# Recommender network on 8 cores: weight tiles kept in a ring of columns, brought in transfers of 2048 columns

### Which function is being tuned?

```python
x0 = concat([u, it, num_vec, cat_vec])            # 1024 x 2624, f32; lookups, and 13 numeric features times num_W
x = x0
for i in range(4):                                # Wc: 4 x 2624 x 2624
    x = x0 * (x @ Wc[i] + bc[i]) + x
h = relu(x0 @ W0 + b0)                            # W0: 2624 x 1024
for i in range(3):                                # Wh: 3 x 1024 x 1024
    h = relu(h @ Wh[i] + bh[i])
out = sigmoid(concat([x, h]) @ Wf + bf)
```

### Which lines change?

The 7 slots of `raw` and `w_lo` become one ring of 18432 columns. Tiles are packed one behind the other; one that no longer fits opens the next round at column 0. Up to the first tile of N3 a round is cut into transfers of 2048 columns, so that one transfer can hold the end of a tile and the start of the next (the last of a round is 1024 to 3071 columns); the tiles of N3, H1b, H2a, H2b and L3 keep the transfers they had. A transfer waits until TensorE has finished the last tile that lies under any of its columns, and ScalarE waits for every transfer that covers the piece it copies. `w_hi`, the pieces of ScalarE and VectorE and TensorE's products stay.

```diff
-RAW, HEADS = 7, 4
+HEADS, ROW, RING = 4, 2048, 9 * 2048
+N_SEMS = 24
...
+    _size = len(_ph.tiles[_t]) * _ph.width(_t)
+    if _at + _size > RING:
+        _at = 0
+        ROUNDS.append([])
+    START.append(_at)
+    ROUNDS[-1].append(len(START) - 1)
+    _at += _size
...
+TRANSFERS = []
+for _r, _tiles in enumerate(ROUNDS):
+    _free = [i for i in _tiles if TILES[i][0].name not in ("N3", "H1b", "H2a", "H2b", "L3")]
+    _size = end_of(_free[-1]) if _free else 0
+    _ends = list(range(ROW, _size - ROW // 2, ROW)) + [_size] if _size else [0]
+    for i in _tiles:
+        if i not in _free:
+            ph, t = TILES[i]
+            _ends += [START[i] + b for _, b in ph.transfers(t)]
+    TRANSFERS += [(_r, a, b) for a, b in zip([0] + _ends, _ends) if b > a]
+
+def covering(i, a, b):
+    r = [r for r, tiles in enumerate(ROUNDS) if i in tiles][0]
+    return [k for k, (q, c, d) in enumerate(TRANSFERS) if q == r and c < START[i] + b and d > START[i] + a]
+
+def overwritten(k):
+    r, c, d = TRANSFERS[k]
+    return max((i for tiles in ROUNDS[:r] for i in tiles if START[i] < d and end_of(i) > c), default=None)
...
-        raw = sb("raw", [P, RAW, SLOT])
+        raw = sb("raw", [P, RING])
...
-            for i, (ph, t) in enumerate(TILES):
+            for k, (_, c0, c1) in enumerate(TRANSFERS):
+                now = begins_with(k)
...
-                if i >= RAW:
-                    sp.wait_ge(s_pe, pe_after(i - RAW))
+                if overwritten(k) is not None:
+                    sp.wait_ge(s_pe, pe_after(overwritten(k)))
...
-                for a, b in ph.transfers(t):
-                    src = stream[AT_STREAM[i] + P * a:AT_STREAM[i] + P * b].rearrange("(p c) -> p c", p=P)
-                    sp.dma_start(slot(raw, i, a, b), src).then_inc(loaded(i, a)[0], 16)
+                src = stream[at_stream:at_stream + P * (c1 - c0)].rearrange("(p c) -> p c", p=P)
+                sp.dma_start(raw[:, c0:c1], src).then_inc(landed(k)[0], 16)
+                at_stream += P * (c1 - c0)
...
-                    act.wait_ge(*loaded(i, a))
-                    nc.scalar.copy(slot(w_hi, i, a, b), slot(raw, i, a, b)).then_inc(s_hi, 1)
+                    for k in covering(i, a, b):
+                        if k > waited:
+                            act.wait_ge(*landed(k))
+                            waited = k
+                    nc.scalar.copy(w_hi[:, i % HEADS, a:b], in_ring(raw, i, a, b)).then_inc(s_hi, 1)
```

More of the change, by code:

```diff
@@ L139 @@
         TILES.append((PH[_name], _t))
-PIECES_BEFORE, PE_BEFORE, AT_STREAM = [0], [0], [0]
+PIECES_BEFORE, PE_BEFORE, START, ROUNDS = [0], [0], [], [[]]
+_at = 0
 for _ph, _t in TILES:
@@ L144, with end_of, begins_with @@
     PE_BEFORE.append(PE_BEFORE[-1] + (_ph.spans[_t][1] - _ph.spans[_t][0] if _ph.closes(_t) else 1))
-    AT_STREAM.append(AT_STREAM[-1] + P * len(_ph.tiles[_t]) * _ph.width(_t))
-IN_LOADS = [i for i, (_ph, _t) in enumerate(TILES) if len(_ph.transfers(_t)) > 1]
+    _size = len(_ph.tiles[_t]) * _ph.width(_t)
+    if _at + _size > RING:
+        _at = 0
+        ROUNDS.append([])
+    START.append(_at)
+    ROUNDS[-1].append(len(START) - 1)
+    _at += _size
+def end_of(i):
+    ph, t = TILES[i]
+    return START[i] + len(ph.tiles[t]) * ph.width(t)
+TRANSFERS = []
[5 more added lines that the diff above has]
+        if i not in _free:
+            ph, t = TILES[i]
+            _ends += [START[i] + b for _, b in ph.transfers(t)]
[6 more added lines that the diff above has]
+    return max((i for tiles in ROUNDS[:r] for i in tiles if START[i] < d and end_of(i) > c), default=None)
+def begins_with(k):
+    r, c, d = TRANSFERS[k]
+    return [i for i in ROUNDS[r] if c <= START[i] < d]
 BIAS_ROW0, _row = {}, 0
@@ L240, in sem @@
             return ctx.enter_context(nc.semaphore(name))
-        raw = sb("raw", [P, RAW, SLOT])
-        w_lo = nc.alloc_sbuf_tensor_at("w_lo", [P, RAW, SLOT], f32r, offset=nc.sbuf_base - RAW * SLOT * 4)
+        raw = sb("raw", [P, RING])
+        w_lo = nc.alloc_sbuf_tensor_at("w_lo", [P, RING], f32r, offset=nc.sbuf_base - RING * 4)
         w_hi = sb("w_hi", [P, HEADS, SLOT], f32r)
@@ L283, in build @@
         s_gather = [sem(f"s_gather{q}") for q in range(len(N_GATHERS))]
-        s_raw = [sem(f"s_raw{r}") for r in range(RAW)]
-        s_load = {(i, n): sem(f"s_load{i}_{n}") for i in IN_LOADS
-                  for n in range(len(TILES[i][0].transfers(TILES[i][1])))}
+        s_raw = [sem(f"s_raw{r}") for r in range(N_SEMS)]
         s_hi, s_lo, s_pe = sem("s_hi"), sem("s_lo"), sem("s_pe")
@@ L297, in build, with in_ring, landed @@
         block = ctx.enter_context(nc.Block())
[L299 to L307, removed]
+        def in_ring(buf, i, a, b):
+            return buf[:, START[i] + a:START[i] + b]
+        def landed(k):
+            return s_raw[k % N_SEMS], 16 * (k // N_SEMS + 1)
         def stationary(kind):
@@ L314, in _ @@
             sp.dma_start(small[:], small_in).then_inc(s_small, 16)
-            for i, (ph, t) in enumerate(TILES):
-                if i == SP_BIAS_OUT:
+            at_stream = 0
+            for k, (_, c0, c1) in enumerate(TRANSFERS):
+                now = begins_with(k)
+                if SP_BIAS_OUT in now:
                     sp.wait_ge(s_bias_split, 2)
@@ L320, in _ @@
                                      b[0:N_BIAS_ROWS].bitcast(f32)).then_inc(s_bias_out, 16)
-                if i == SP_FW_BIAS:
+                if SP_FW_BIAS in now:
                     sp.wait_ge(s_bias_out, 32)
@@ L325, in _ @@
                         sp.dma_start(fw[FW_ROWS:P, 0:n].bitcast(f32), bias_dram[:, r0:r0 + n]).then_inc(s_fw_bias, 16)
-                if i == SP_ROWS:
+                if SP_ROWS in now:
                     for name, p0, n, w in (("L1", L1_AT, N_CROSS, XB), ("L2", L2_AT, N_CROSS, XB), ("H", H_AT, N_HB, BANK)):
@@ L332, in _ @@
                                          ).then_inc(s_rows, 16)
-                if i >= RAW:
-                    sp.wait_ge(s_pe, pe_after(i - RAW))
-                if i == SP_L3_BIAS:
+                if overwritten(k) is not None:
+                    sp.wait_ge(s_pe, pe_after(overwritten(k)))
+                if SP_L3_BIAS in now:
                     r0 = BIAS_ROW0["L3"] * P
@@ L444, in _ @@
                     act.wait_ge(s_pe, pe_after(i - HEADS))
+                waited = -1
                 for n, (a, b) in enumerate(ph.splits(t)):
@@ L562, in _ @@
                     dve.wait_ge(s_hi, PIECES_BEFORE[i] + n + 1)
-                    nc.vector.tensor_tensor(slot(w_lo, i, a, b), slot(raw, i, a, b), slot(w_hi, i, a, b),
+                    nc.vector.tensor_tensor(in_ring(w_lo, i, a, b), in_ring(raw, i, a, b), w_hi[:, i % HEADS, a:b],
                                             ALU.subtract).then_inc(s_lo, 1)
@@ L668, in rest_products_of @@
                     pe.wait_ge(s_lo, piece_with(i, c, off))
-                    mm = product(i, c, operands(ph)[0], pos, w_lo[:, i % RAW], off, stop=ends)
+                    mm = product(i, c, operands(ph)[0], pos, in_ring(w_lo, i, 0, end_of(i) - START[i]), off, stop=ends)
                     if ends:
@@ L681, in rest_products @@
                         pe.wait_ge(s_lo, piece_with(i, c, off))
-                        mm = product(i, c, hi, pos, w_lo[:, i % RAW], off, stop=ph.closes(t) and j == len(slabs) - 1)
+                        mm = product(i, c, hi, pos, in_ring(w_lo, i, 0, end_of(i) - START[i]), off, stop=ph.closes(t) and j == len(slabs) - 1)
                 mm.then_inc(s_pe, 1)
@@ L762, in _ @@
                             a, n = off + ph.at[c], ph.chunks[c]
-                            pe.wait_ge(*loaded(i, off + ph.at[ph.spans[t][0]]))
-                            mm = nc.tensor.matmul(ps[:, c, 0:n], y_plain[:, pos - DIRECT_AT, :], raw[:, i % RAW, a:a + n],
+                            for k in covering(i, j * ph.width(t), (j + 1) * ph.width(t)):
+                                pe.wait_ge(*landed(k))
+                            mm = nc.tensor.matmul(ps[:, c, 0:n], y_plain[:, pos - DIRECT_AT, :], in_ring(raw, i, a, a + n),
                                                   start=False, stop=False)
@@ L789, in _ @@
                                 product(i, c, lo, pos, heads, off)
-                            mm = product(i, c, hi, pos, w_lo[:, i % RAW], off, stop=(j == len(slabs) - 1))
+                            mm = product(i, c, hi, pos, in_ring(w_lo, i, 0, end_of(i) - START[i]), off, stop=(j == len(slabs) - 1))
                         mm.then_inc(s_pe, 1)
@@ L836 @@
     weights = {"wc": v["Wc"], "w0": v["W0"][None], "wh": v["Wh"], "w3t": w3t}
-    blocks = []
+    laid = []
     for ph, t in TILES:
@@ L849 @@
                                   axis=1)
-        blocks += [tile[:, a:b].reshape(-1) for a, b in ph.transfers(t)]
-    stream = np.concatenate(blocks)
+        laid.append(tile)
+    rounds = [np.concatenate([laid[i] for i in tiles], axis=1) for tiles in ROUNDS]
```

(1 more changed line is left out.)

### What did one profiled run look like?

One profiled execution on the slowest core, in us unless ns is written; L12 is line 12 of the kernel. 1 busy time (PEld: TensorE's weight loads), 2 busy tenths in 40 slices (PEclk: granted clock), 3 DMA queues, 4 the chain that ended last, 5 costly groups with the idle time before them and its releaser, 6 DMA issues.

```text
span 421.7 us, 4567 instructions; the slowest of 8 cores (417.9 to 421.7 us)
## 1 busy us (share of the span) xinstructions
PE 383.6 (91%) x1806; PEld 323.4 (77%) x1806; DVE 331.5 (79%) x241; ACT 274.1 (65%) x227; POOL 52.2 (12%) x37
## 2 busy tenths in 40 slices
PE   0777579999989999999998999999999898999997
PEld 0455258889868998999986998998987665888876
DVE  1577768678787897788997697797888798799796
ACT  2666556566564864868866565965776776676663
POOL 3888830000000000101110000200000000000000
PEclk9999779999998999999998999999999996999999
DMA  8999999999999999999999999999999999999990
GB/s 213 327 307 319 254 350 338 333 347 334 347 335 334 344 328 336 341 329 340 336 346 334 331 341 343 338 336 336 326 353 337 335 321 345 326 318 325 336 319 9
DMA packets 20446, 135.45 MB, mean 321 GB/s; under 512 B 2645, under 2 KB 3046, under 8 KB 9286
## 3 DMA queue, kind: packets, MB, share of 16 engines
q1 hardware_dynamic: 19502, 134.19, 95.1%
q0 software_dynamic: 896, 0.92, 1.4%
q10 hardware_dynamic: 28, 0.05, 0.0%
HBM read 135.03 MB, written 0.13 MB: 321 GB/s over the span
## 4 chain that ended last, share of the span: by engine, by line
PE 61%; DMA 29%; DVE 4%; ACT 3%; issue 1%; SPq 1%; ACTq 0%; DVEq 0%
PE ps L642 57%; DMA raw<-stream 29%; DVE w_lo L563 4%; ACT w_hi L449 3%; PE ps L593 1%; PE ps L600 1%; DVE x L491 1%; SPq L341 0%; PE ps L614 0%; PE ps L704 0%; PE ps L764 0%; PE ps L697 0%; DVE x L508 0%; PE ps L820 0%; SPq L314 0%
## 5 line engine op out<-in xcount | busy, mean ns | idle before, releaser
L563 DVE TENSOR_TENSOR w_lo<-raw,w_hi 128x2624 fp32r<-128x2624 f32 (+9 forms) x150 | 291.9, 1976 | 72.8 <-ACT w_hi L449 69.5
L449 ACT CAST w_hi<-raw 128x2624 fp32r<-128x2624 f32 (+9 forms) x150 | 243.0, 1645 | 97.1 <-DMA raw<-stream 94.4
L642 PE MATMUL ps<-w_hi,xT_hi 128*128 128x438 f32 (+3 forms) x252 | 60.6, 375 | 1.7 <-ACT w_hi L449 1.7
L642 PE MATMUL ps<-w_hi,xT_lo 128*128 128x438 f32 (+3 forms) x252 | 59.2, 369 | 0.0
L642 PE MATMUL ps<-w_lo,xT_hi 128*128 128x438 f32 (+3 forms) x252 | 58.2, 364 | 0.0
L642 PE MATMUL ps<-w_hi,x0T_hi 128*128 128x512 f32 (+4 forms) x194 | 57.2, 372 | 0.1
L642 PE MATMUL ps<-w_hi,x0T_lo 128*128 128x512 f32 (+4 forms) x194 | 56.3, 367 | 0.0
L642 PE MATMUL ps<-w_lo,x0T_hi 128*128 128x512 f32 (+4 forms) x194 | 51.1, 375 | 2.9 <-DVE w_lo L563 2.8
L642 PEld LDWEIGHTS ps<-w_hi,xT_hi 128*128 128x128 f32 (+1 forms) x252 | 45.8, 192 | 6.6 <-issue 4.0
L642 PEld LDWEIGHTS ps<-w_hi,xT_lo 128*128 128x128 f32 (+1 forms) x252 | 48.0, 195 | 2.9
L642 PEld LDWEIGHTS ps<-w_lo,xT_hi 128*128 128x128 f32 (+1 forms) x252 | 46.1, 189 | 4.2 <-DVE w_lo L563 1.5
(11 more groups left out here) (73 smaller groups left out, 185.9 us busy)
## 6 DMA issues: line engine op xcount, KB each, us to landing
raw<-stream SPq DMA_DIRECT2D x60, 1312.0 KB, 18.7
raw<-stream SPq DMA_DIRECT2D x23, 1024.0 KB, 16.6
raw<-stream SPq DMA_DIRECT2D x28, 512.0 KB, 16.7
raw<-stream SPq DMA_DIRECT2D x4, 1280.0 KB
raw<-stream SPq DMA_DIRECT2D x3, 656.0 KB
raw<-stream SPq DMA_DIRECT2D x2, 867.0 KB, 13.4
raw<-stream SPq DMA_DIRECT2D x6, 289.0 KB, 15.6
raw<-stream SPq DMA_DIRECT2D x2, 704.0 KB, 16.0
```

Of the source, the lines that this page charges most:

```text
L449: nc.scalar.copy(slot(w_hi, i, a, b), slot(raw, i, a, b)).then_inc(s_hi, 1)
L563: nc.vector.tensor_tensor(slot(w_lo, i, a, b), slot(raw, i, a, b), slot(w_hi, i, a, b), ALU.subtract).then_inc(s_lo, 1)
L642: return nc.tensor.matmul(ps[:, ph.bank0 + c, 0:n], st[where, pos, :], moving[where, a:a + n], start=start, stop=stop, skip_group_check=ph ...
```

### What were the times without the change?

| | |
|---|---|
| time, median of 3 (lowest to highest) | 420.61 us (420.2 to 420.93) |
| profiled execution: its own time / span of its slowest core | 423.5 us / 421.7 us |
| spans of the 8 cores | 417.9 to 421.7 us |
| TensorE matmul / weight load busy | 383.6 us (91%) / 323.4 us (77%) |
| VectorE / ScalarE busy | 331.5 us (79%) / 274.1 us (65%) |
| DMA moved | 135.45 MB in 20446 packets, mean 321 GB/s |
| ScalarE's copy waits for a transfer | 94.4 us in 80 waits |

### What was predicted before the run?

The prediction took DMA and TensorE to bound the kernel closely together. It added 0.6 us for shorter rows, 0.4 us for tiles whole later and 0 for lost depth to 420.6 us, giving 421.6 us, range 417.0 to 425.5.

### Faster or slower?

The edit cost 0.75% of the run time.

The changed kernel takes 423.39 us (median of 11 runs, 422.45 to 427.46) against 420.58 us (11 runs, 419.95 to 422.02) beside it: 2.8 us more, a ratio of 1.0075, 95% interval 1.006 to 1.0091. Slower, inside the range given, but near three times the 1.0 us of the sum.

The account below looks back on a forecast made before the run.

Parts of the forecast that it names:

- Where the limit lies: Whole kernel: DMA engines (share 0.99 to 1.00) and TensorE (busy nearly throughout the two long middle stretches) bound it closely together.
- The depth: Transfers queued ahead in the ring: about one transfer less, 1.05 MB or 3.1 us, but the queue stays filled: 0.
- The length of a row: About 100 MB of the stream: rows of 8192 bytes, not 10496, cost 1.2 us, half of it showing: +0.6 us.
- Tiles that become whole later: Tiles in the ring: whole up to 3.1 us later, less evenly, felt by TensorE in a few places: +0.4 us.
- The other side: Stream where it is the limit: rows of 8192 bytes move 1 to 2% faster, gaining 2.5 us: 418.1 us; faster 0.32.

### Why the direction was right and the size was not

The main cause of the 2.8 us (ratio 1.0075) is that the DMA engines run dry once, at the turn from the second to the third cross layer (L1 to L2, with the two tiles of H0a between them): 4.4 us on the slowest core of the profiled run. The ring holds only 14016 columns ahead of TensorE there, where the slots held 18368, while TensorE completes no tile for 10.1 us. With a ring wider by 128 columns, in which one more tile fits into that round (16640 columns), the share stays at 0.97 to 1.01 and the time is that of before (ratio 0.9996, interval 0.9962 to 1.003). With the kernel before unchanged but for seven transfers issued later at that place (13120 columns), the time is 0.86% above before (interval 0.51 to 1.2%). Both results point to the stock at the turn: with more of it the loss went away, and with less of it alone a loss came. Two limits stay. The wider ring also moves where later rounds end, and the later transfers were measured with cores at a granted clock near 0.91, where the idle stretch was 8.5 us.

- Where the limit lies: the prediction said that DMA and TensorE bound the kernel closely together. That fits: on the slowest core 4.4 us went without transfers, and the median rose by 2.8 us. How the one became the other was not followed.
- The depth, and this is the step that failed: it said that the ring takes away about one transfer, 1.05 MB, and that against 16.6 to 18.7 us from issue to landing the queue stays filled, "0". Both halves were taken as means over the stream. The loss of depth changes from tile to tile: at the turn it is 4352 columns, 2.2 MB, because the unused end of a round (2528 columns) comes on top of the unissued piece between a transfer's edge and a tile's (1888). And the wait that the stock must bridge is longest there: 10.1 us on the slowest core of the changed kernel, 7.8 us on that of the wide ring, where after the first tiles of the stream no other tile is more than 5.2 us behind the one before it. The term was worth about 0.8% (0.75% with the narrow ring, -0.04% with the wide one, each beside the kernel before on its own chips), some 3 us.
- The length of a row: it priced rows of 8192 bytes in place of 10496 at 0.6 us. Nothing of that shows: the stretch at 127 to 209 us ran at 338 GB/s against 335, single packets of 8192 and of 10496 bytes moved at 21.4 bytes per ns each on one chip, and the wide ring with the same rows is at the time of before. But its interval leaves room for 0.3%, 1.3 us, so a cost of 0.6 us is not ruled out. Clearly shorter rows do cost: with each full tile cut into rows of 8192 and 2304 bytes the kernel took 1.33% more, some 5.6 us, at a DMA share of 1.00.
- Tiles that become whole later: it gave +0.4 us. The wide ring has this too and shows no loss; 0.4 us would lie inside its 0.3%, so this term is neither shown nor ruled out.
- The other side, rows of 8192 bytes that move faster, was not seen either. The sign of the sum came from two terms that no run shows, +0.6 and +0.4 us, while the cause sat in the term set at 0; that the direction was right is luck.
- Not tried: what each of the two parts of the missing 4416 columns is worth alone. With the narrow ring and one transfer for each tile (15744 columns when TensorE has finished H0a) one run with all cores at the full clock took 420.35 us, beside 417.77 to 420.22 us of before.

The dry stretch does not cost every core the same. In windows of 2 us of the changed kernel, at 234 us, of cores 0, 1 and 3 (core 2 is shown above):

```profile
core 0: us, PE busy (x) PEld busy (x) DVE busy (x) ACT busy (x) POOL busy (x), PEclk, DMA share, GB/s
...
234.00:236.00 2.00, 2.00 (x13) 1.88 (x12) 0.35 (x2) 0.79 (x2) 0.00 (x0) 1.00 1.04 426
...
core 1: us, PE busy (x) PEld busy (x) DVE busy (x) ACT busy (x) POOL busy (x), PEclk, DMA share, GB/s
...
234.00:236.00 2.00, 2.00 (x12) 1.89 (x11) 2.00 (x2) 0.92 (x1) 0.00 (x0) 1.00 0.20 78
...
core 3: us, PE busy (x) PEld busy (x) DVE busy (x) ACT busy (x) POOL busy (x), PEclk, DMA share, GB/s
...
234.00:236.00 2.00, 2.00 (x13) 1.87 (x13) 0.79 (x1) 0.15 (x1) 0.00 (x0) 1.00 1.02 426
```

Core 1 gets 78 GB/s and core 2 gets 82, while cores 0 and 3, which were short of transfers up to 4 us earlier (core 0 had 147 GB/s at 230 us, core 3 had 209 and 147), run at 426, far above the 335 to 345 of the rest of the run, and so regain part of what they lost. Core 0 ended at 415.8 us and core 1 at 420.1 us. The idle time alone does not give this order: core 5, with a DMA share of 0.91 at 228 to 240 us, ended at 420.1 us too. The metric takes the slowest core, so one core's gain does not pay for another's loss.

### What carries over to other kernels?

The depth of a prefetch buffer is not its size. Count, for each tile, what is issued and not yet consumed when it completes, with the unused end of each round and the piece that an edge holds back, and set the lowest count against the longest time in which nothing is freed, not against a mean. A buffer that is ample through 400 us can run dry at one turn; a change of 128 columns that moves where the round ends can undo it. The same count can pass at one speed of the consumer and fail at a lower one: with 16640 columns ready the engines stayed busy at a granted clock near 0.98 and fell to a share of 0.61 to 0.77 near 0.91.

### What did the runs show of the hardware?

A core's stream can run at 414 to 430 GB/s for some 2 to 6 us, against some 340 over the long stretches with all eight cores streaming. In the 2 us at 234 us the fast ones were cores 0, 3, 4 and 7, the ones short of transfers 1, 2, 5 and 6 (78, 82, 172 and 90 GB/s), one of each in every pair 0/1, 2/3, 4/5, 6/7. Each core's windows are counted from its own first instruction, and no run here shows that the cores began together, so that the fast and the dry windows fall at the same moment is likely but not shown. The Trainium skill, HBM Reference, section "Specifications (TRN2)", says that the two cores of a pair share one memory domain, about 358 GB/s each, and that a core streaming alone reaches about 425 GB/s. The trace agrees with both figures in size: some 340 GB/s with all cores streaming, 414 to 430 at most. That the neighbour's dry stretch is what set the speed free is not borne out in every window: at 236 us core 4 had 430 GB/s and core 5 had 373, more together than twice 358.

Rows of 8192 and 10496 bytes move at the same rate (21.4 bytes per ns in one packet for both, two kernels on one chip), rows of 2304 bytes 7% slower (20.0), with all engines busy.
